# A bound and a skip rule on the row gathers of a two-layer graph network

### Which function is being tuned?

```python
h_s, h_v = ...                    # 64 scalars and 32 vectors of 3: 160 floats a node
w = silu(edge_scalars @ fc_w1 * _inv(R)) @ fc_w2 * _inv(FC_HID)
es = h_s[edge_src]                # the gather, 103,125 rows in each layer
ev = h_v[edge_src]
m_s1 = w1 * es * e0
m_v1 = (w2 * es)[:, :, None] * e1[:, None, :]
...
agg_s = segment_sum(mid_s, edge_dst, num_segments=n)
...
x = layernorm(x + layer(x, src, dst, ...))     # twice, with different layers
```

### Which lines change?

Each gather names the last row of the table as its bound, `n_pad - 1`, and states that an index beyond it is passed over, where before no bound was given and an index out of range counted as an error.

```diff
                         pool.indirect_dma_start(
                             out=rows[:, q, h], out_offset=None, in_=h_dram[l],
                             in_offset=bass.IndirectOffsetOnAxis(ap=idx[:, par, 2 * q + h:2 * q + h + 1], axis=0),
+                            bounds_check=n_pad - 1, oob_is_err=False,
                         ).then_inc(e.rows[q], 16)
```

### What does the profiler show before the change?

The page is one execution under the profiler, slowest core; times in us unless marked ns, Lnnn a source line. Parts: engine busy times, 40 slices in busy tenths (PEclk is TensorE's granted clock), DMA queues, the critical chain, the costliest instruction groups (busy, mean ns, idle before and its releaser), DMA issues.

```text
span 2214.8 us, 45852 instructions
## 1 busy us (share of the span) xinstructions
PE 1927.5 (87%) x11139; PEld 1180.3 (53%) x11139; DVE 1357.7 (61%) x4414; ACT 459.3 (21%) x1250; POOL 1583.2 (71%) x1700
## 2 busy tenths in 40 slices
PE   5798988898898998898858989989899999898897
PEld 4344544544544544544555555656556556565555
DVE  6666566666666666666484565655555555555654
ACT  0121122121122121121212222222222222222222
POOL 4677777777777777777435777777777777777776
PEclk9989899989999988999787898998988889889988
DMA  4333333333333333333212222222222222222222
GB/s 129 96 90 95 90 92 91 95 90 95 90 94 90 95 88 88 94 89 95 68 45 65 70 71 71 70 71 71 71 70 70 68 71 71 71 70 70 70 72 79
DMA packets 141038, 179.46 MB, mean 81 GB/s; under 512 B 59877, under 2 KB 98949, under 8 KB 140682
## 3 DMA queue, kind: packets, MB, share of 16 engines
q0 software_dynamic: 77568, 132.49, 22.9%
q1 hardware_dynamic: 63082, 42.47, 6.9%
q10 hardware_dynamic: 288, 3.21, 0.4%
HBM read 171.77 MB, written 6.14 MB: 80 GB/s over the span
## 4 chain that ended last, share of the span: by engine, by line
PE 22%; issue 22%; DMA 20%; POOL 16%; DVE 15%; DVEq 3%; SPq 1%; POOLq 1%; ACT 1%; ACTq 0%
DMA rows<-h_rows,idx 17%; POOL rows L498 16%; DVE prod L750 7%; PE ps L580 4%; DMA edge_in<-in_edge 3%; PE ps L570 3%; DVE prod L746 3%; PE ps L556 3%; PE ps L589 3%; PE ps L574 2%; DVEq L759 1%; PE ps L680 1%; PE ps L676 1%; DVE hidden L1043 1%; PE ps L558 1%
## 5 line engine op out<-in xcount | busy, mean ns | idle before, releaser
L498 POOL DMA_INDIRECT rows<-h_rows,idx x1616 | 1531.7, 948 | 571.8 <-issue 411.5
L746 DVE TENSOR_TENSOR prod<-ps,rows 128x256 f32<-128x256 f32 x808 | 340.6, 422 | 414.4 <-DMA rows<-h_rows,idx 179.9
L750 DVE TENSOR_TENSOR prod<-ps,rows 128x288 f32<-128x288 f32 (+1 forms) x1616 | 576.1, 398 | 0.0
L512 ACT ACTIVATE hidden<-ps 128x128 f32<-128x128 f32 (+1 forms) x808 | 244.8, 329 | 1445.9 <-PE ps L556 559.8
L589 PE MATMUL ps<-sel,part 128*128 128x96 f32 (+2 forms) x2828 | 413.9, 278 | 59.6 <-DVE acc L763 36.9
L589 PEld LDWEIGHTS ps<-sel,part 128*128 128x128 f32 (+2 forms) x2828 | 359.7, 186 | 176.2 <-DVE acc L763 55.1
L574 PE MATMUL ps<-weights,hidden 128*128 128x192 f32 x1616 | 416.5, 386 | 29.2 <-DVE prod L750 27.8
L580 PE MATMUL ps<-prod,whot 128*32 128x416 f32 (+1 forms) x3232 | 381.4, 548 | 0.4 <-issue 0.4
L574 PEld LDWEIGHTS ps<-weights,hidden 128*128 128x128 f32 x1616 | 287.9, 212 | 169.5 <-ACT hidden L512 86.8
L763 DVE TENSOR_TENSOR acc<-acc,ps 128x256 f32 (+1 forms) x404 | 156.8, 388 | 278.6 <-issue 232.3
L570 PE MATMUL ps<-weights,hidden 64*128 64x224 f32 x1616 | 281.1, 426 | 13.4 <-DVE prod L750 12.6
(11 more groups left out here) (123 smaller groups left out, 897.9 us busy)
## 6 DMA issues: line engine op xcount, KB each, us to landing
edge_in<-in_edge SPq DMA_DIRECT2D x101, 256.0 KB
rows<-h_rows,idx POOLq DMA_INDIRECT x1616
edge_in<-in_edge SPq DMA_DIRECT2D x202, 20.0 KB
idx<-in_src SPq DMA_DIRECT2D x202, 4.0 KB
h_rows<-h_out SPq DMA_DIRECT2D x8, 400.0 KB, 2.8
x_rows<-in_x_rows SPq DMA_DIRECT2D x5, 400.0 KB, 4.0
attr<-in_attr ACTq DMA_DIRECT2D x1, 1616.0 KB, 9.8
weights<-in_weights ACTq DMA_DIRECT2D x1, 1520.0 KB, 6.4
```

Of the source, the lines that this page charges most:

```text
L498: pool.indirect_dma_start(out=rows[:, q, h], out_offset=None, in_=h_dram[l], in_offset=bass.IndirectOffsetOnAxis(ap=idx[:, par, 2 * q + h: ...
L512: act.activation(hidden[:, q * wide:(q + 1) * wide], hid_ps[:, q * wide:(q + 1) * wide], ACT.Silu, scale=scale).then_inc(e.hidden, 1)
L746: dve.tensor_tensor(prod[:, q, :, 0:2 * S].rearrange("p h (k c) -> p h k c", k=2), w[:, :, 0:2 * S].rearrange("p h (k c) -> p h k c", k=2) ...
L750: ins_ = dve.tensor_tensor(prod[:, q, h, 2 * S:layer.pn].rearrange("p (k i c) -> p k i c", k=layer.k, i=3), spread(w[:, h, 2 * S:layer.wn] ...
```

### How fast was the old version?

| what | value |
|---|---|
| time, median of 3 runs | 2215.52 us (2213.54 to 2215.76) |
| the profiled execution's own time | 2216.62 us |
| its span in the profile | 2214.8 us |
| TensorE (PE) busy | 1927.5 us (87%) |
| GpSimd (POOL) busy | 1583.2 us (71%) |
| VectorE (DVE) busy | 1357.7 us (61%) |
| ScalarE (ACT) busy | 459.3 us (21%) |
| mean DMA rate | 81 GB/s |
| mean granted TensorE clock | 0.889 of full speed |

### What was predicted before the run?

GpSimd's gathers were taken to bound the kernel, 1,616 at a 1.25 us pitch making 2,020 of 2,215 us. With register write and comparison both hidden, 2215.5 + 0 = about 2,216 us, range 2,185 to 2,290 us.

### What happened to the run time?

New time over old: 1.0358, so slower.

The kernel became slower: 2294.55 us (median of 4 runs, 2292.69 to 2296.65) against 2214.53 us before (4 runs, 2213.42 to 2215.76). The ratio is 1.0358, with a 95% interval of 1.0342 to 1.0375, so about 80 us more. The span of the profiled execution grew from 2214.8 to 2292.7 us, by 77.9 us.

A forecast was written before the change was run, and what follows sets the result against it.

The forecast's parts named there:

- What bounds the kernel: Both edge layers: GpSimd's gathers set the pace, 1.25 us apart, 2,020 of 2,215 us; TensorE close behind.
- the slack in the second layer: Second edge layer: 418 gathers fill 550 us, 1.32 us each, so some slack is left there.
- The register write for each gather: GpSimd's queue: possibly one more write per gather, disappearing in the 0.30 us between two gathers.
- Comparing the indices with the bound: Inside each gather: perhaps a comparison per index, likeliest lost in the 0.95 us, adding 0 us.
- The price of each 10 ns a gather: All 1,616 gathers: every 10 ns of comparison costs at most 16 us.
- The way named for the other side: Gathers: checking and skipping costs some 50 ns each, 81 us, so 2,296 us; slower had chance 0.34.
- the prediction's own strongest rival: Gathers: slower by some 50 ns each for checking and skipping, 2,296 us; chance of slower 0.34.

### Why was the prediction wrong?

The prediction was no change, 2,216 us, with a range of 2,185 to 2,290 us. The kernel took 2294.55 us.

**What bounds the kernel: right, but for the slack in the second layer.** It said that GpSimd's gathers set the pace in both layers at a pitch of 1.25 us, with TensorE close behind. The pitch grew to 1.30 us, and the stretch of gathers with it in both layers: by 38.5 us in the first and by 41.6 us in the second, where 807 pitches of 53 ns make 42.8. The idle time ahead of the gathers stayed (571.8 us before, 566.1 us after), and TensorE's busy time in 800 us of the first layer fell from 711 to 697 us. The prediction also read 418 gathers in 550 us as 1.32 us each and saw some slack in the second layer. That was a misreading: the 550 us begin at 1150 us, and this layer's first gather starts at 1178.0 us, so the 418 gathers fill 522 us, 1.25 us each. The second layer had no more slack than the first.

**The register write for each gather costs nothing: right in the price, not in the reason.** The prediction had the write disappear in the 0.30 us between two gathers. The trace has 1,616 new writes of 29 ns on GpSimd's queue, and the 0.30 us stayed 0.30. With the bound written once a layer, so 2 writes instead of 1,616, the kernel still took 2296.02 us. But the writes did not need the pause: one at 601.2 us ran inside the gather of 601.10 to 602.09 us, and the last write started 6.0 us, more than four gathers, ahead of the last gather. GpSimd's queue runs ahead of its gathers, so a write is done before its gather starts.

**Comparing the indices with the bound is lost in the 0.95 us that a gather keeps GpSimd busy: wrong, and this step failed.** The prediction had no row for this term and put its likeliest price at zero, without a reason. The main cause of the 80 us is that a gather with a bound keeps GpSimd busy for 53 ns longer, a median of 999 ns instead of 946, for all 1,616 gathers: 85.6 us, of which 80 us show in the time, since the idle time before the gathers fell by 5.7 us. The bound by itself does this. The skip rule without a bound left the kernel at 2216.1 us. The bound without the skip rule took 2317.74 us.

**The price of each 10 ns a gather, at most 16 us: right.** 53 ns gives at most 85.6 us, and 80 came. The way named for the other side, 50 ns a gather and 2,296 us, is what happened, 1.5 us off. That it came so close is in part luck: no row had given the 50 ns, and multiplied out in full they make 81 us, where the measured 53 ns make 85.6 us and 5.7 us came back. Slower had a chance of 0.34 against 0.44 for no change, and the range ended at 2,290 us, short of the time of the prediction's own strongest rival.

The mistake was to treat the time inside the instruction as a place where work can hide. The queue ahead of the gathers is such a place here, since the register writes ran there at no cost. The 0.95 us is not: what is added to it is added to the time from one gather to the next, which went from 1.25 to 1.30 us. The Trainium skill, DMA: Bandwidth & Descriptors, section SWDGE vs HWDGE vs iDMA, says that the descriptors of a DMA issued from GpSimd are computed by a program on one of its cores. If that program also checks every index, a longer gather is to be expected. The runs agree as far as they go, since the cost with 128 indices (53 ns) is higher than with 64 (39 ns), but they do not show the program itself, nor how it checks.

What the runs leave open is the makeup of the 53 ns. With gathers of 64 rows the bound cost 39 ns (903 to 942), which suggests some 25 ns fixed and 0.22 ns an index, but the two sizes fix no more than a straight line. Why a bound that reports costs 13 to 16 ns more than one that passes over (1015 against 1002 and 999 ns) was not followed up.

### What carries over to other kernels?

Where an engine prepares one transfer after another with only a fixed pause between them, an option on the transfer is paid at every one of them: read the duration of that instruction first, multiply its likely growth by the count, and do not assume growth of zero because no index is out of range. Here a bound that no index ever reached cost 3.6%, so if the indices are known to be valid, state none; if a bound is needed, the form that passes over was the cheaper one, by 13 to 16 ns a gather. Instructions that the queue can run ahead of a busy engine, such as a register write, can be free at the same time. Before the length of a stretch is divided by a count, look whether the work runs in all of the stretch: the slack that the prediction saw was 28 us without a gather.

### What did the runs show of the hardware?

- A bound adds 53 ns to a gather of 128 rows of 640 bytes when out-of-range indices are passed over, and 69 ns when they are reported (946, 999 and 1015 ns), with every index in range. By itself the pass-over flag adds nothing that can be measured (949 ns, where another run without a bound had 949 ns too).
- The gather's time hardly depends on how many rows it fetches: without a bound 946 ns for 128 rows and 903 ns for 64. Half the rows save 43 ns, under 5%, so one gather of 128 rows is far cheaper for GpSimd than two of 64 (by an estimate, 2 x 903 = 1,806 ns). The Trainium skill, DMA: Bandwidth & Descriptors, section Anatomy of one DMA — SWDGE (gpsimd) path, calls descriptor generation small and variable, with many descriptors possible before the added cost shows. For the step from 64 to 128 rows the traces agree that the added cost is small, 43 ns; what a kernel of 1,616 gathers pays is the 0.9 us for which GpSimd is busy even with 64 rows.
- Between two gathers GpSimd paused 0.30 us in every one of these kernels, apart from a few longer waits, with or without a semaphore hold or a register write between them in the program.
- GpSimd's queue runs register writes ahead of its gathers: a write of 29 ns started at 601.2 us, inside the gather of 601.10 to 602.09 us, and the last write started 6.0 us before the last gather.
